# Half-filled filter blocks of two channel groups packed into one block, in a convolution stage on TensorE

### What is the reference?

```python
def conv(x, w3, w7, w15, w_mix):            # x: [4, 512, 16, 32]
    x_flat = x.reshape(b, l, h * d).transpose(0, 2, 1)
    outs = [_causal_dwconv(x_flat, w) for w in (w3, w7, w15)]
    y = jnp.concatenate(outs, axis=1)
    y = y.reshape(b, h, n_scales * d, l).transpose(0, 3, 1, 2)
    return jnp.einsum('blhm,dm->blhd', y, w_mix)
...
x = x + _L0_conv_ref(_gn(x), L0_conv_gate_w, L0_conv_w1, L0_conv_w2, L0_conv_w3)
x = x + _L1_conv_ref(_gn(x), L1_conv_w3, L1_conv_w7, L1_conv_w15, L1_conv_w_mix)
x = x + _L2_conv_ref(_gn(x), L2_conv_w3, L2_conv_w7, L2_conv_w15, L2_conv_w_mix)
x = x + _L3_conv_ref(_gn(x), L3_conv_w3, L3_conv_w7, L3_conv_w15, L3_conv_w_mix)
```

### What was edited?

The last blocks of an even group and of the next odd group of the same scale in one head are put into one block: the odd group's rows in partitions 0 to 63, the even group's in 64 to 127. Its operand is a new tile, `shared`, of six slots. ScalarE fills it from `split`, with two copies of 64 partitions for each of ten fillings in a layer (two of the eight pairs of groups are filled in halves). Each task has one block less. The ring has 36 blocks instead of 48, with other places, and the load of a head is one to three transfers for whole blocks and two of 64 partitions for the shared block. `squares` now lies in the memory of `rowed`; VectorE zeroes the lead columns of `shared` once, and one `norm_first` moves behind a `low`.

```diff
+def head_shared(h):
+
+    units = head_units(h)
+    return next((m, m + 1) for m in range(2) if units[m][0] == units[m + 1][0] and units[m][1] % 2 == 0)
+
+
+def head_parts(h):
+
+    return [(s, j, windows(s) - (m in head_shared(h))) for m, (s, j) in enumerate(head_units(h))]
+
+
+def head_tile(h):
+
+    return head_units(h)[head_shared(h)[0]][1] // 2
+
...
 def head_windows(h):
 
-    return sum(windows(s) for s, _ in head_units(h))
+    return sum(n for _, _, n in head_parts(h)) + 1
...
-RING = 48
-RING_PLACE = {11: 0, 12: 15, 6: 30, 13: 0, 14: 15, 15: 30, 10: 0, 7: 15, 8: 30, 9: 39, 0: 0, 1: 6, 2: 15, 3: 24, 4: 30, 5: 36}
+RING = 36
+RING_PLACE = {11: 0, 12: 14, 6: 28, 13: 0, 14: 14, 15: 0, 10: 14, 7: 28, 8: 0, 9: 16, 0: 8, 1: 24, 2: 0, 3: 14, 4: 19, 5: 28}
...
+TILE_SLOT = {1: 0, 6: 0, 2: 1, 4: 2, 5: 3, 7: 4, 0: 4, 3: 5}
+SLOTS = 6
+SHARES = ((1, 0), (2, 0), (1, 1), (2, 1), (4, None), (5, None), (7, None), (3, None), (6, None), (0, None))
+SHARE_AFTER_PIECE = {5: (1,), 9: (2,), 11: (3,), 17: (4,), 18: (5,), 21: (6, 7, 8)}
+SHARE_AFTER_TASK = {9: (9,)}
+SHARE_AFTER_PLACE = {8: (9,)}
...
+        shared = sb("shared", [P, SLOTS, 2, BATCH, LEAD + P], f32r)
         scaled = [sb(f"scaled{i}", [P, COLS]) for i in range(SCALED)]
-        squares = sb("squares", [P, SQUARES, COLS])
+        squares = rowed[:, 0:PAIR].rearrange("p b q n -> p (b q) n")[:, 0:SQUARES]
...
-                for s, j0, n, taken in head_runs(h):
-                    at, width = (RING_PLACE[h] + taken) * 2 * P, windows(s) * P
+                for s, j0, n, taken, count in head_runs(h):
+                    at, width = (RING_PLACE[h] + taken) * 2 * P, count * P
                     sp.dma_start(ring[:, at:at + 2 * n * width].bitcast(f32).rearrange("p (a n) -> p a n", n=width),
                                  filter_rows[:, 2 * (l * GROUPS + j0):2 * (l * GROUPS + j0 + n), SCALE_AT[s]:SCALE_AT[s] + width]).then_inc(ring_in[h], 16)
+                at = (RING_PLACE[h] + head_windows(h) - 1) * 2 * P
+                for half, m in zip((1, 0), head_shared(h)):
+                    s, j, count = head_parts(h)[m]
+                    begin = SCALE_AT[s] + count * P
+                    sp.dma_start(ring[half * P // 2:(half + 1) * P // 2, at:at + 2 * P].bitcast(f32).rearrange("p (a n) -> p a n", n=P),
+                                 filter_rows[P // 2:P, 2 * (l * GROUPS + j):2 * (l * GROUPS + j + 1), begin:begin + P]).then_inc(ring_in[h], 16)
...
+            def share(l, i):
+                tile, pair = SHARES[i]
+                slot, bs = TILE_SLOT[tile], batches(pair)
+                piece = l * len(PIECES) + max(PIECE_OF[j, pair] for j in (2 * tile, 2 * tile + 1)) + 1
+                act.wait_ge(high_ok, piece)
+                act.wait_ge(low_ok, piece)
+                if slot_free(l, i) is not None:
+                    act.wait_ge(head_done, slot_free(l, i))
+                for half, j in ((1, 2 * tile), (0, 2 * tile + 1)):
+                    nc.scalar.activation(shared[half * P // 2:(half + 1) * P // 2, slot, :, bs.start:bs.stop, LEAD:LEAD + P],
+                                         split[P // 2:P, j, :, bs.start:bs.stop, LEAD:LEAD + P].bitcast(f32), ACT.Copy).then_inc(shared_ok, 1)
...
                 for i in range(5, len(PIECES)):
                     high(l, i)
+                    for k in SHARE_AFTER_PIECE.get(i, ()):
+                        share(l, k)
...
-                    for a in range(windows(s)):
-                        kernel_hi, kernel_lo = (ring[:, (2 * at + part * windows(s) + a) * P:(2 * at + part * windows(s) + a + 1) * P]
+                    for a in range(count):
+                        kernel_hi, kernel_lo = (ring[:, (2 * at + part * count + a) * P:(2 * at + part * count + a + 1) * P]
                                                 for part in range(2))
...
+                a = head_parts(h)[head_shared(h)[0]][2]
+                kernel_hi, kernel_lo = (ring[:, (2 * at + part) * P:(2 * at + part + 1) * P] for part in range(2))
+                x_hi, x_lo = (shared[:, TILE_SLOT[head_tile(h)], part, bs.start:bs.stop, LEAD - a:LEAD - a + P] for part in range(2))
+                pe.wait_ge(shared_ok, 2 * (l * len(SHARES) + SHARE_OF[head_tile(h), pair] + 1))
+                nc.tensor.matmul(place, kernel_hi, x_hi, start=False, stop=False)
+                nc.tensor.matmul(place, kernel_lo, x_hi, start=False, stop=False)
+                last = nc.tensor.matmul(place, kernel_hi, x_lo, start=False, stop=True)
                 last.then_inc(head_done, 1)
```

More of the change, by code:

```diff
@@ L52, in head_units @@
     return [divmod(3 * h + m, GROUPS) for m in range(3)]
+def head_shared(h):
[5 more added lines that the diff above has]
+    return head_units(h)[head_shared(h)[0]][1] // 2
 def head_runs(h):
     runs, taken = [], 0
-    for s, j in head_units(h):
-        if runs and runs[-1][0] == s:
+    for s, j, n in head_parts(h):
+        if runs and runs[-1][0] == s and runs[-1][4] == n:
             runs[-1][2] += 1
         else:
-            runs.append([s, j, 1, taken])
-        taken += windows(s)
+            runs.append([s, j, 1, taken, n])
+        taken += n
     return runs
 def head_windows(h):
-    return sum(windows(s) for s, _ in head_units(h))
+    return sum(n for _, _, n in head_parts(h)) + 1
 HEAD_ORDER = (11, 12, 6, 13, 14, 15, 10, 7, 8, 9, 0, 1, 2, 3, 4, 5)
@@ L110, with slot_free @@
     RING_AFTER.append(max((_n + 1 for _n, (_layer, _head, _) in enumerate(TASKS) if (_layer, _head) in _old), default=None))
-    RING_COUNT.append((_l + 1) * len(head_runs(_h)))
+    RING_COUNT.append((_l + 1) * (len(head_runs(_h)) + 2))
+TILE_SLOT = {1: 0, 6: 0, 2: 1, 4: 2, 5: 3, 7: 4, 0: 4, 3: 5}
[4 more added lines that the diff above has]
+SHARE_AFTER_PLACE = {8: (9,)}
+SHARE_OF = {(t, pair): max(i for i, (tile, part) in enumerate(SHARES) if tile == t and same_batches(part, pair))
+            for t in range(GROUPS // 2) for pair in (0, 1, None)}
+def slot_free(l, i):
+    tile, pair = SHARES[i]
+    first = l * LAYER_TASKS + next(n for n, (h, part) in enumerate(LAYER_ORDER) if head_tile(h) == tile and same_batches(part, pair))
+    return max((n + 1 for n, (_, h, part) in enumerate(TASKS[:first])
+                if TILE_SLOT[head_tile(h)] == TILE_SLOT[tile] and same_batches(part, pair)), default=None)
 BANKS = 5
@@ L1001, in conv_part @@
         ring_in = [sem(f"ring_in{h}") for h in range(HEADS)]
+        shared_ok = sem("shared_ok")
         lane_step = sem("lane_step")
@@ L1138, in _ @@
                 high(0, i)
+                if i == 2:
+                    share(0, 0)
+                if i == HALVES - 1:
+                    share(0, 1)
             lane_roots(1)
@@ L1144, in _ @@
                 high(0, i)
+                for k in SHARE_AFTER_PIECE.get(i, ()):
+                    share(0, k)
             for l in range(1, LAYERS):
@@ L1148, in _ @@
                     square(base + k)
+                    for i in SHARE_AFTER_TASK.get(k, ()):
+                        share(l - 1, i)
                 root(l, 0)
@@ L1155, in _ @@
                 square(base + TAIL + 5)
+                share(l, 0)
                 high(l, 3)
@@ L1160, in _ @@
                     high(l, i)
-            for n in range((LAYERS - 1) * LAYER_TASKS, LAYERS * LAYER_TASKS):
-                place(n)
+                    for k in SHARE_AFTER_PIECE.get(i, ()):
+                        share(l, k)
+            for k in range(LAYER_TASKS):
+                place((LAYERS - 1) * LAYER_TASKS + k)
+                for i in SHARE_AFTER_PLACE.get(k, ()):
+                    share(LAYERS - 1, i)
         @block.vector
@@ L1273, in _ @@
             lane_centre(0)
+            nc.vector.memset(shared[:, :, :, :, 0:LEAD].bitcast(f32), 0.0).then_inc(split_zeroed, 1)
             lane_sums(1)
@@ L1279, in _ @@
             for i in range(HALVES):
-                if i + 1 < HALVES:
+                if i + 1 < HALVES and i != 2:
                     norm_first(i + 1)
@@ L1283, in _ @@
                 if i == 2:
+                    norm_first(i + 1)
                     lane_sums(PAIR)
@@ L1401, in head @@
                 if n == 0:
-                    pe.wait_ge(split_zeroed, 1)
+                    pe.wait_ge(split_zeroed, 2)
                 pe.wait_ge(ring_in[h], 16 * RING_COUNT[i])
@@ L1408, in head @@
                 at = RING_PLACE[h]
-                units = head_units(h)
-                for u, (s, j) in enumerate(units):
+                for u, (s, j, count) in enumerate(head_parts(h)):
                     if u:
@@ L1423, in head @@
                             pe.wait_ge(low_ok, piece)
-                        last = nc.tensor.matmul(place, kernel_hi, x_lo, start=False, stop=(u == len(units) - 1 and a == windows(s) - 1))
-                    at += windows(s)
+                        nc.tensor.matmul(place, kernel_hi, x_lo, start=False, stop=False)
+                    at += count
+                a = head_parts(h)[head_shared(h)[0]][2]
```

(1 more changed line is left out.)

### Where does the old version spend its time?

The page is one execution under the profiler, slowest core; times in us unless marked ns, Lnnn a source line. Parts: engine busy times, 40 slices in busy tenths (PEclk is TensorE's granted clock), DMA queues, the critical chain, the costliest instruction groups (busy, mean ns, idle before and its releaser), DMA issues.

```text
span 1087.6 us, 14391 instructions
## 1 busy us (share of the span) xinstructions
PE 1034.2 (95%) x5287; PEld 867.6 (80%) x5288; DVE 478.6 (44%) x657; ACT 318.0 (29%) x435; POOL 130.4 (12%) x169
## 2 busy tenths in 40 slices
PE   5579999999999999999999999879999999999998
PEld 3267888888888888888878888678889988898887
DVE  5763154145146245145154272366136942586011
ACT  2512144244144144144144352214201320132122
POOL 2030121121112211121111121100000000000000
PEclk9759999999999999999999999989999999999999
DMA  9563116944962985953976949755374466437473
GB/s 394 234 261 120 29 29 256 387 148 159 395 237 78 400 312 214 392 185 120 409 271 252 387 150 398 274 203 213 103 232 153 146 231 216 140 118 260 142 230 108
DMA packets 70367, 244.33 MB, mean 225 GB/s; under 512 B 6336, under 2 KB 36160, under 8 KB 55424
## 3 DMA queue, kind: packets, MB, share of 16 engines
q1 hardware_dynamic: 62112, 220.82, 53.1%
q0 software_dynamic: 8080, 23.07, 8.9%
q10 hardware_dynamic: 144, 0.02, 0.0%
HBM read 136.15 MB, written 111.94 MB: 228 GB/s over the span
## 4 chain that ended last, share of the span: by engine, by line
PE 71%; DMA 12%; DVE 9%; SPq 3%; issue 3%; ACT 2%; POOL 0%; DVEq 0%; ACTq 0%; POOLq 0%
PE gate_ps L931 13%; PE up_ps L931 12%; DMA w_raw<-in_w13T 10%; PE head_ps L1420 9%; PE head_ps L1424 9%; PE head_ps L1421 9%; PE y_ps L918 8%; PE y_ps L921 4%; SPq L408 3%; PE hT_ps L940 2%; DVE scaled L1215 1%; PE xT_ps L908 1%; DVE split L1225 1%; PE xT_ps L849 1%; DMA block_row<-normal,fetch 1%
## 5 line engine op out<-in xcount | busy, mean ns | idle before, releaser
L1420 PE MATMUL head_ps<-split,ring 128*128 128x256 f32 (+1 forms) x657 | 225.4, 343 | 1.5 <-ACT split L1110 1.3
L1424 PE MATMUL head_ps<-split,ring 128*128 128x256 f32 (+1 forms) x657 | 220.9, 336 | 0.3 <-DVE split L1225 0.3
L1421 PE MATMUL head_ps<-split,ring 128*128 128x256 f32 (+1 forms) x657 | 220.3, 335 | 0.0
L931 PE MATMUL gate_ps<-front 128*128 128x512 f32 x560 | 177.1, 398 | 2.6 <-DVE xT_lo L785 1.4
L931 PE MATMUL up_ps<-front 128*128 128x512 f32 x560 | 173.5, 392 | 0.0
L800 DVE TENSOR_TENSOR hidden<-silu,up_ps 128x1024 f32<-128x1024 f32 x35 | 42.7, 1221 | 238.3 <-ACT silu L586 238.3
L1420 PEld LDWEIGHTS head_ps<-split,ring 128*128 128x128 f32 x657 | 124.4, 189 | 15.4 <-issue 2.2
L1424 PEld LDWEIGHTS head_ps<-split,ring 128*128 128x128 f32 x657 | 124.3, 189 | 14.8 <-DVE split L1225 0.5
L1421 PEld LDWEIGHTS head_ps<-split,ring 128*128 128x128 f32 x657 | 124.7, 190 | 13.5
L931 PEld LDWEIGHTS up_ps<-front 128*128 128x128 f32 x560 | 105.7, 189 | 22.4
L931 PEld LDWEIGHTS gate_ps<-front 128*128 128x128 f32 x560 | 102.9, 189 | 23.7 <-DVE front L749 2.2
(11 more groups left out here) (179 smaller groups left out, 1104.8 us busy)
## 6 DMA issues: line engine op xcount, KB each, us to landing
filters<-rows SPq DMA_DIRECT2D x56, 1568.0 KB, 18.4
w_raw<-in_w13T SPq DMA_DIRECT2D x32, 1024.0 KB, 11.0
ring<-filters SPq DMA_DIRECT2D x15, 1920.0 KB, 7.6
w_raw<-in_w2T SPq DMA_DIRECT2D x16, 1024.0 KB, 5.3
ring<-filters SPq DMA_DIRECT2D x21, 768.0 KB, 4.6
ring<-filters SPq DMA_DIRECT2D x12, 1152.0 KB, 5.6
rows<-in_x SPq DMA_DIRECT2D x4, 1024.0 KB, 8.1
normal<-rows SPq DMA_DIRECT2D x4, 1024.0 KB, 17.9
```

The source lines that it names most:

```text
L931: last = nc.tensor.matmul(o[:, n, :], a[:, k, :], b[:, k, t, n * 512:(n + 1) * 512], start=(k == 0 and a is xT_hi and b is w13_hi), stop=( ...
L1420: nc.tensor.matmul(place, kernel_hi, x_hi, start=(u == 0 and a == 0), stop=False)
L1421: nc.tensor.matmul(place, kernel_lo, x_hi, start=False, stop=False)
L1424: last = nc.tensor.matmul(place, kernel_hi, x_lo, start=False, stop=(u == len(units) - 1 and a == windows(s) - 1))
```

### How fast was the old version?

| | |
|---|---|
| median of three runs | 1090.68 us (1089.37 to 1091.12) |
| profiled execution | 1089.27 us, its span 1087.6 us |
| TensorE busy | 1034.2 us (95%) |
| VectorE, ScalarE busy | 478.6 us (44%), 318.0 us (29%) |
| convolution layers | from about 715 us to the end |
| 800 to 825 us (512-column tasks) | TensorE busy 25.00 us, VectorE 8.89, ScalarE 3.16 |
| 850 to 870 us (after a layer's start) | TensorE busy 20.00 us, VectorE 19.25, ScalarE 6.09 |
| 715 to 1088 us, sum | TensorE busy 362.89 of 373 us, VectorE 172.97, ScalarE 81.43 |
| granted TensorE clock | 1.00 of full from 740 to 1065 us |

### Faster or slower?

Run time went down by 1.4%.

| | before | after |
|---|---|---|
| median | 1090.9 us (1089.37 to 1091.54) | 1075.45 us (1074.41 to 1076.62) |
| ratio, 95% interval | | 0.9861 [0.9844, 0.9878] |
| span of the profiled execution | 1087.6 us | 1073.8 us |
| TensorE busy | 1034.2 us | 1007.8 us |
| ScalarE busy | 318.0 us | 371.7 us |

What follows compares the result with a forecast made beforehand. From 715 us on TensorE was taken to bound the kernel, issuing matmuls without a gap. 1090.7 us less 33.9 for removed matmuls plus 3 for waits gave 1059.8, predicted as 1060 us, range 1056 to 1067.

Steps and rivals of the forecast that it cites:

- The count and price of the removed work: Three convolution layers: 90 long matmuls at 0.234 us and 108 short at 0.119 us go, 33.9 us in all.
- ScalarE is busy for under a third of the stage, so its own time is hidden: From 715 us on: the 20 copies added per layer on ScalarE cost no time of their own.
- ScalarE's lateness: Convolution layers: ScalarE's added copies may make it late; one of three places given waits of about 1 us each.
- The ring: 48 head loads: with the smaller ring, TensorE waiting about 0.75 us in each would return 36 us, giving 1093 us.
- the load of head 13: Filter ring: this load has 7.8 us to arrive instead of 8.5, in four transfers instead of one; about 1 us wait.
- The 3 us for small waits: Three places, ScalarE's and VectorE's lateness and the filter loads of heads 13 and 12: about 1 us each.

### Why was the prediction wrong?

Forecast were 1060 us, 31 us below the kernel before, in a range of 1056 to 1067; measured were 1075.45 us, a ratio of 0.9861 [0.9844, 0.9878].

**The count and price of the removed work were right.** The forecast took 198 matmuls away, 90 of 512 columns at 0.234 us and 108 of 256 columns at 0.119 us, 33.9 us in all. The profile has exactly as many less. With the whole change in place and ScalarE's last-layer queue reordered, the last layer was 12.8 us shorter than before: the 11.3 us of the removed matmuls, and the 1.7 us that TensorE had waited there in the kernel before (together 13.0). That kernel took 1061.24 us, 29.9 us less than the 1091.12 us of the kernel before beside it. That this lies near the 1060 us forecast is in part luck, as the 1.7 us were not in the forecast.

**"ScalarE is busy for under a third of the stage, so its own time is hidden" is the step that failed.** A share of the whole stage says nothing of one place in an engine's order. This is the main cause of the outcome: in the last of the three layers ScalarE also places the transposed results, and TensorE, before its third transpose back, waits for the first placing, which frees one of two banks. The change put ten copies of 1.06 us ahead of that placing. The first four fitted into gaps in which ScalarE had waited anyway: from the high part just ahead of them to the last one it took 9.1 us in both kernels (973.49 to 982.58 us after, 987.07 to 996.15 us before). The last six took 6.4 us at a stretch and came on top. TensorE, having less to do, also arrived about 2.6 us sooner. So the wait grew from 1.7 to 10.9 us (1.7 + 2.6 + 6.4 = 10.7), the clock fell to 1.2 GHz in it, and the first eight matmuls behind it started 0.43 us apart instead of 0.23, 1.7 us more in all. The last layer took 121.1 us, where it had taken 121.0: its whole gain of 11.3 us was lost.

Each part is shown by a run. Two placings moved ahead of the last six copies: wait 4.4 us, 1068.25 us. Placings spread among the copies: no wait, 1061.24 us, 14.2 us below the changed kernel. Six such copies added to the kernel before and nothing else: wait 8.3 us, 1098.97 us, 7.9 us slower. No copies at all: wait 4.3 us, 1067.28 us, which is the early arrival by itself, with a fall of the clock behind it.

The queue could have been read before. The waits of the kernel before had TensorE waiting 1.7 us for the first placing: there was no slack there at all, so every microsecond of added work that ScalarE's own gaps (1.4 us before each of these high parts) did not take up had to show, and the 2.6 us by which TensorE came sooner could not be gained either. The forecast did say that ScalarE's lateness could show, but put only about 1 us on it. The one wait for the shared operand, in the first layer, was 0.4 us; the wait for the placing was 10.9.

The Trainium skill, PSUM — Partial Sum Buffer, section Engine vs sequencer instructions, states that the queues of ScalarE, VectorE and GpSimd are strict FIFO. The traces agree: the placing, whose transpose had been issued at 971.06 us, started at 989.71, right behind six copies, none of which a matmul was waiting for.

**The ring was the wrong danger.** The forecast's strongest way to a loss was TensorE waiting for filters. One wait of 0.5 us is found, at 865 us, for the load of head 13 that the forecast had named. With the copies left out, a ring of 48 blocks instead of 36 took 1065.83 us against 1067.28; the intervals overlap, so a cost of about 1.5 us is possible and not shown.

**The 3 us for small waits were too few.** Outside the last layer 7.5 us of the expected gain are missing between the two profiled executions, 5.2 in the first layer of the stage and 2.3 in the second (by the medians about 7 in all). In the second, the steps around the matmuls of the statistics, where VectorE's sums are waited for, became 1.3 us longer (TensorE comes to them sooner, which would explain it); 0.5 us is the wait for filters; the last 0.5 us is spread thin.

In the first layer 1.6 us went with the copies (124.2 us with them, 122.6 without): TensorE waited 0.4 us for a shared tile and 0.5 us for ScalarE to free a bank, right behind copies. About 1.5 us more went with the clock. Some 17 us into this layer a wait of 1.5 us for VectorE ended, where it had been 1.1 us in the kernel before; behind it the granted clock averaged 0.60 over 4 us in the kernel after and in the one without copies. In the kernel without copies and with 48 blocks it stayed at 1.00 behind the same wait, and the layer took 121.0 us. These are single executions, and why the clock fell in some and not in another stays open. The last 2 us are in longer waits for VectorE at the layer's start and end. A lower clock at the very start of the layer hardly lengthened it: the kernel before had 0.88 from 716 to 728 us and took 130.3 us, the same kernel with six copies added in the last layer 0.76 and 130.5 us. The change also moved `squares` into the memory of `rowed` and one `norm_first` behind a `low`; no run tested these two by themselves.

### What carries over to other kernels?

Before giving an idle engine more work, walk its program order, not its busy share: find each instruction on it that another engine waits for, and look in the waits of the old trace for one that already ends a wait there. That place has no slack: of the work added ahead of it, all that does not fit into gaps of the same engine on the way there shows in full, whatever the average says. When the bounding engine is relieved, it also arrives sooner at such a place, and what it saves up to there is lost until the chain behind the wait is shortened or reordered.

### What did the runs show of the hardware?

- A copy of 64 partitions is no cheaper than one of 128. On ScalarE 64 x 512 took 630 ns (24 of them, 15.1 us), where the high parts of 128 x 512 took 632 ns; 64 x 1024 took 1057 ns. Packing two halves into one tile therefore cost ScalarE two full copies here. The Trainium skill, ScalarE: Activation LUTs, section Step-by-step: what each stage is for, states 0.833 ns for each element of a lane; the trace agrees: 512 elements more cost 427 ns, 0.834 ns each.
- A wait of TensorE can cost more than itself, and not in proportion to its length. In the last layer the clock stayed at 2.4 GHz behind a wait of 1.7 us. Behind longer waits the matmuls ran at 1.2 GHz for a while, which added 1.2 us behind 8.3 us, 1.7 behind 10.9, 1.5 behind 4.4, and 2.7 behind 4.3 us in the kernel without copies.
- A short wait went with a fall of the clock too. In the first layer the clock fell to 1.2 GHz behind a wait of 1.5 us in all four profiled kernels with the ring of 36 blocks, and not in the one with the copies left out and 48 blocks, nor behind 1.1 us in the kernel before.
